# Rewriting the prologue of a selective-scan recurrence: loads on two queues, convolution taps from PSUM, rotary angles by small matmuls, fewer softplus operations

**Profile.** One profiled execution on the slowest core, in us unless ns is written; L12 is line 12 of the kernel. 1 busy time (PEld: TensorE's weight loads), 2 busy tenths in 40 slices (PEclk: granted clock), 3 DMA queues, 4 the chain that ended last, 5 costly groups with the idle time before them and its releaser, 6 DMA issues.

```text
span 825.7 us, 10446 instructions
## 1 busy us (share of the span) xinstructions
PE 658.9 (80%) x3440; PEld 430.7 (52%) x3441; DVE 534.1 (65%) x918; ACT 344.5 (42%) x458; POOL 166.5 (20%) x116
## 2 busy tenths in 40 slices
PE   1443766668589999976889999998725999999983
PEld 1111222224568888873344444434524888888872
DVE  3479999996985566645656767642464665556634
ACT  1244544455333333323325444454104556655630
POOL 0710655554910000000000000000002322222200
PEclk9965999999589999988759999999756999999996
DMA  4100000002001121002000000001803911111004
GB/s 92 38 0 0 0 0 0 0 0 77 25 1 39 42 72 38 13 0 102 0 1 1 1 2 1 2 1 57 310 0 117 327 60 38 35 35 38 26 19 159
DMA packets 32186, 36.59 MB, mean 44 GB/s; under 512 B 6761, under 2 KB 28508, under 8 KB 32156
## 3 DMA queue, kind: packets, MB, share of 16 engines
q1 hardware_dynamic: 29948, 30.16, 11.3%
q0 software_dynamic: 2208, 6.03, 2.3%
HBM read 31.08 MB, written 5.11 MB: 44 GB/s over the span
## 4 chain that ended last, share of the span: by engine, by line
PE 65%; DVE 17%; issue 8%; POOL 4%; DMA 2%; ACT 2%; SPq 1%; DVEq 0%; POOLq 0%; ACTq 0%
PE ps L712 10%; PE ps L1559 10%; PE ps L1544 8%; PE ps L1023 7%; PE ps L724 6%; PE ps L999 5%; DVE arena_high L323 5%; PE ps L1046 4%; POOL arena_high L442 3%; PE ps L1553 2%; PE ps L987 2%; DMA posT<-in_fside_BxSx 2%; DVE arena L271 2%; DVE xn L179 2%; PE ps L1057 1%
## 5 line engine op out<-in xcount | busy, mean ns | idle before, releaser
L1173 DVE TENSOR_REDUCE arena<-ps 128x2 f32<-128x512 f32 x128 | 82.5, 686 | 47.8 <-PE ps L999 47.7
L712 PE MATMUL ps<-xr,gu_r 128*128 128x512 f32 x384 | 95.0, 405 | 7.2 <-DVE gu_r L638 3.9
L999 PE MATMUL ps<-arena 32*128 32x512 f32 x256 | 97.5, 706 | 3.2 <-DVE arena L1173 3.2
L1132 ACT ACTIVATE arena_high<-ps 128x1024 f32<-128x1024 f32 x64 | 65.5, 1023 | 82.8 <-PE ps L1030 79.5
L1649 DVE TENSOR_TENSOR up_r<-arena,up_r 128x1024 fp32r<-128x1024 f32 x46 | 56.2, 1224 | 65.2 <-ACT up_r L1601 65.2
L1559 PE MATMUL ps<-arena,arena_high 128*128 x368 | 85.0, 385 | 2.3 <-ACT arena_high L1611 2.3
L184 POOL TENSOR_TENSOR rstd<-vareps,minushalf 128x8 f32<-128x8 f32 x4 | 8.5, 2133 | 387.5 <-DVE vareps L174 387.5
L712 PEld LDWEIGHTS ps<-xr,gu_r 128*128 128x128 f32 x384 | 74.0, 196 | 23.2 <-DVE gu_r L638 4.0
L389 PE MATMUL ps<-arena_high,ident 128*128 128x512 f32 x128 | 61.9, 606 | 24.9 <-POOL arena_high L442 24.9
L1023 PE MATMUL ps<-arena 32*128 32x512 f32 x256 | 77.8, 671 | 0.5 <-DVE arena L1191 0.5
L1559 PEld LDWEIGHTS ps<-arena,arena_high 128*128 128x128 f32 x368 | 69.4, 193 | 11.3 <-issue 2.5
(11 more groups left out here) (282 smaller groups left out, 1067.4 us busy)
## 6 DMA issues: line engine op xcount, KB each, us to landing
arena<-in_L_ffn_w SPq DMA_DIRECT2D x16, 1024.0 KB, 7.9
arena<-in_L_ffn_Wg SPq DMA_DIRECT2D x8, 256.0 KB, 2.9
arena<-in_L_ffn_Wu SPq DMA_DIRECT2D x8, 256.0 KB, 3.5
arena<-in_L_ffn_Wd SPq DMA_DIRECT2D x8, 256.0 KB, 2.7
X<-in_x SPq DMA_DIRECT2D x1, 1024.0 KB, 6.3
xn_d<-xn SPq DMA_DIRECT2D x1, 1024.0 KB, 4.9
xn<-y_d SPq DMA_DIRECT2D x2, 512.0 KB, 4.4
xnT<-y_d SPq DMA_DIRECT2D x2, 512.0 KB, 6.6
```

The lines of the kernel that those rows point to most:

```text
L712: mm = nc.tensor.matmul(ps[:, 2 * f + g, :], gu_r[:, slot, wp, g, c, f * P:(f + 1) * P], xr[:, xp, c, th * 512:(th + 1) * 512], start=(c = ...
L999: nc.tensor.matmul(ps[:, ring_bank(n), :], group(qT, r)[:, un, q0:q0 + P], group(km, r)[:, un, b, 2 * jp:2 * jp + 2, :].rearrange("p j k - ...
L1132: nc.scalar.activation(probs[:, o % 2, kc, half, :, :, :].rearrange("p r j q -> p (r j q)"), ps[:, 2 * (p % 2):2 * (p % 2) + 2, :].rearran ...
L1173: v.tensor_reduce(out, ps[:, ring_bank(n), :].rearrange("p (j k) -> p j k", j=2), AX.X, ALU.max, negate=True).then_inc(T["ring"], 1)
```

**Starting point.**

| | us |
|---|---|
| median of 3 runs | 829.92 (828.96 to 831.23) |
| the profiled execution's own time | 827.53 |
| its span | 825.7 |
| busy TensorE matmul | 658.9 (80%) |
| busy VectorE | 534.1 (65%) |
| busy ScalarE | 344.5 (42%) |
| busy GpSimd | 166.5 (20%) |

**Task.**

```python
x = x + tanh(g_xattn[0]) * ssm(ctx_1024, layernorm(x), ...)
x = x + tanh(g_ffn[0]) * ffn0(layernorm(x), ...)
x = x + tanh(g_xattn[1]) * attention(layernorm(x), ctx_1024, pos, pos, ...)
x = x + tanh(g_ffn[1]) * ffn1(layernorm(x), ...)

def ssm(hidden_states, z, ...):            # DM=128, DI=256, DS=16, DC=4, DR=8
    x = einsum('ed,bld->bel', in_proj_w, hidden_states)
    xc = causal depthwise convolution of x with conv_w, 4 taps
    u = silu(xc + conv_b)
    x_dbl = einsum('ke,bel->bkl', x_proj_w, u)
    dt_lo, Bm, Cm = x_dbl[:, :DR], x_dbl[:, DR:DR + DS], x_dbl[:, DR + DS:]
    delta = softplus(einsum('er,brl->bel', dt_proj_w, dt_lo) + dt_proj_b)
    A = -exp(A_log)
    # over l: state = state * exp(delta A) + (delta u) B;  y = sum_n state C
    y = (y + D * u) * silu(z)              # z is layernorm(x), read as [b, DI, L]
    return swapaxes(y, 1, 2)

# angles of the attention, base 10000, two position axes:
ang = pos[..., :, None] * freqs; cos(ang), sin(ang)
```

**Change tried.** Loads: SyncE's queue keeps the identity, the input projection, the context (now in two halves), `x_w`, `dt_w`, X and `before`; ten small loads are issued by ScalarE. Each group has a semaphore of its own. The bias of `dt_proj` is loaded as a ninth row of `dt_wT`, against a row of ones in `dt_lo`. Convolution: ScalarE writes the last tap from PSUM, VectorE adds the three others, reading the projection in PSUM; the padded copy is gone. Angles: positions are loaded as eight rows without a transpose, and sixteen small products with one-row frequency matrices replace two wide ones, behind the input projection. Softplus: the maximum reads PSUM and is joined with the subtraction, 1 + exp moves to ScalarE, one table set serves Exp and Ln. B and C: the three-way bf16 split reads PSUM and has five operations in place of seven. The gate Silu normalizes X itself (scale and bias by token), so the first scaled LayerNorm is left out, and it comes before the sines.

```diff
-    freq = np.zeros((2, P), np.float32)
+    freq = np.zeros((NT, 2, NT, P), np.float32)
...
-        freq[(p // 4) % 2, p] = np.float32(10000.0) ** np.float32(-((p // 2) % 2) / 2)
+        for t in range(NT):
+            freq[t, (p // 4) % 2, t, p] = np.float32(10000.0) ** np.float32(-((p // 2) % 2) / 2)
...
+        freq = du[0:NT, :, :].rearrange("p e n -> p (e n)").rearrange("p (a t n) -> p a t n", a=2, t=NT)
...
         def ssm_dve(dve):
-            nc.vector.memset(xpad[:, :, :, 0:DC - 1], 0.0).then_inc(S["zero"], 1)
+            nc.vector.memset(dt_lo[:, :], 1.0).then_inc(S["zero"], 1)
...
-            nc.vector.tensor_copy(in_wT[:, :], ps[:, 4, 0:256]).then_inc(S["wTc"], 1)
+            nc.vector.tensor_copy(in_wT[:, :], ps[:, 6, 0:256]).then_inc(S["wTc"], 1)
+            dve.wait_ge(S["wT"], 2)
             for k in range(2):
-                src = ps[:, 5, k * 64:k * 64 + 40]
+                src = ps[:, 7, k * 64:k * 64 + 40]
...
-            nc.vector.tensor_copy(dt_wT[:, :], ps[0:DR, 6, 0:256]).then_inc(S["wTc"], 1)
-            dve.wait_ge(ld_const, 16 * 4)
+            nc.vector.tensor_copy(dt_wT[0:DR, :], ps[0:DR, 7, 256:512]).then_inc(S["wTc"], 1)
+            dve.wait_ge(ld_rows, 16)
+            nc.vector.tensor_copy(rows_bf[:, :, :], rows[:, :].unsqueeze(2).to_broadcast([96, 32, P])).then_inc(S["rows"], 1)
+            dve.wait_ge(ld_cols, 16 * 3)
...
             for e in range(2):
-                nc.vector.tensor_scalar(diag[:, e, :], ident[:, :], cols[:, e, DC + 2:DC + 3], None,
+                x_in = ps[:, 4 + 2 * e:6 + 2 * e, :].rearrange("p a n -> p (a n)").rearrange("p (b l) -> p b l", b=BATCH)
+                o = conv[:, e, :].rearrange("p (b l) -> p b l", b=BATCH)
+                dve.wait_ge(S["tap"], e + 1)
+                for k in range(DC - 1):
+                    back = k + 1
+                    if k:
+                        dve.wait_ge(S["conv"], 3 * e + k)
+                    nc.vector.scalar_tensor_tensor(o[:, :, back:], x_in[:, :, 0:SEQ - back],
+                                                   cols[:, e, DC - 1 - back:DC - back], o[:, :, back:],
+                                                   ALU.mult, ALU.add).then_inc(S["conv"], 1)
+            for e in range(2):
+                nc.vector.tensor_scalar(diag[:, e, :], ident[:, :], cols[:, e, DC + 1:DC + 2], None,
...
-            nc.vector.tensor_copy(rows_bf[:, :, :], rows[:, :].unsqueeze(2).to_broadcast([96, 32, P])).then_inc(S["rows"], 1)
...
-            for e in range(2):
-                dve.wait_ge(S["xpad"], 2 * e + 2)
-                o = conv[:, e, :].rearrange("p (b l) -> p b l", b=BATCH)
-                for k in range(DC):
-                    if k:
-                        dve.wait_ge(S["conv"], DC * e + k)
-                        nc.vector.scalar_tensor_tensor(o, xpad[:, e, :, k:k + SEQ], cols[:, e, k:k + 1], o,
-                                                       ALU.mult, ALU.add).then_inc(S["conv"], 1)
-                    else:
-                        nc.vector.tensor_scalar(o, xpad[:, e, :, 0:SEQ], cols[:, e, 0:1], None,
-                                                ALU.mult).then_inc(S["conv"], 1)
-            ln_scale(dve, 0)
...
-            hi, lo = (c_sb[0:96, k, :].bitcast(BF16)[:, 0:TOK] for k in range(2))
-            dve.wait_ge(S["bc_cp"], 2)
-            nc.vector.tensor_copy(hi, bc[:, 0, :]).then_inc(S["bc_r"], 1)
-            nc.vector.tensor_copy(bc3[0:32, :], bc[0:32, 0, :]).then_inc(S["bc3"], 1)
+            dve.sem_inc(L["xn"], NT)
...
+            x_dbl = ps[0:96, 0:2, :].rearrange("p a n -> p (a n)")
+            dve.wait_ge(S["xdbl_ps"], 2)
+            nc.vector.tensor_copy(bc3[:, :], x_dbl).then_inc(S["bc_r"], 1)
...
-            nc.vector.tensor_tensor(bc[:, 1, :], bc[:, 0, :], hi, ALU.subtract).then_inc(S["bc_r"], 1)
+            nc.vector.tensor_tensor(bc[:, :], x_dbl, bc3[:, :], ALU.subtract).then_inc(S["bc_r"], 1)
...
-            nc.vector.tensor_copy(lo, bc[:, 1, :]).then_inc(S["bc_r"], 1)
-            nc.vector.tensor_copy(bc3[32:64, :], bc[32:64, 1, :]).then_inc(S["bc3"], 1)
+            nc.vector.tensor_copy(bc3[64:96, :], bc[64:96, :]).then_inc(S["bc_r"], 1)
+            nc.vector.tensor_copy(bc3[32:64, :], bc[32:64, :]).then_inc(S["bc3"], 1)
...
-            nc.vector.tensor_tensor(bc[:, 2, :], bc[:, 1, :], lo, ALU.subtract).then_inc(S["bc_r"], 1)
-            dve.wait_ge(S["bc_r"], 4)
-            nc.vector.tensor_copy(bc3[64:96, :], bc[64:96, 2, :]).then_inc(S["bc3"], 1)
...
-            for e in range(2):
-                dve.wait_ge(S["v"], e + 1)
-                nc.vector.tensor_scalar(delta[:, e, :], conv[:, e, :], 0.0, None, ALU.max).then_inc(S["plus"], 1)
-                dve.wait_ge(S["exp"], e + 1)
-                nc.vector.tensor_scalar(dBu[:, e, :], t_exp[:, e, :], 1.0, None, ALU.add).then_inc(S["plus"], 1)
-                dve.wait_ge(S["plus"], 4 * e + 2)
+            nc.vector.tensor_tensor(bc3[64:96, :], bc[64:96, :], bc3[64:96, :], ALU.subtract).then_inc(S["bc3"], 1)
...
+            for k, e in enumerate((1, 0)):
+                v_ps = ps[:, 4 + 2 * e:6 + 2 * e, :].rearrange("p a n -> p (a n)")
+                dve.wait_ge(S["w"], k + 1)
...
-                dve.wait_ge(S["plus"], 4 * e + 3)
-                nc.vector.tensor_tensor(delta[:, e, :], delta[:, e, :], h[:, e, :], ALU.subtract).then_inc(S["plus"], 1)
-                dve.wait_ge(S["plus"], 4 * e + 4)
-                dve.wait_ge(S["log"], e + 1)
+                dve.wait_ge(S["plus"], 2 * k + 1)
+                nc.vector.scalar_tensor_tensor(delta[:, e, :], v_ps, 0.0, h[:, e, :],
+                                               ALU.max, ALU.subtract).then_inc(S["plus"], 1)
+                dve.wait_ge(S["plus"], 2 * k + 2)
+                dve.wait_ge(S["log"], k + 1)
...
-                dve.wait_ge(S["delta"], e + 1)
-                dve.wait_ge(S["u"], e + 1)
+                dve.wait_ge(S["delta"], k + 1)
...
-                dve.wait_ge(S["du"], e + 1)
+                dve.wait_ge(S["du"], k + 1)
...
+            dve.wait_ge(L["rstd"], 1)
+            nc.vector.scalar_tensor_tensor(shift[:, :], meanvar[:, :, 0], -1.0, rstd[:, :],
+                                           ALU.mult, ALU.mult).then_inc(S["shift"], 1)
...
-                dve.wait_ge(S["sz"], e + 1)
+                dve.wait_ge(S["sz"], 4 * e + 4)
...
         def ssm_pe(pe):
-            pe.wait_ge(ld_const, 16 * 4)
-            pe.wait_ge(ld_ssm, 16 * SSM_LOADS)
+            pe.wait_ge(ld_in, 32)
             for e in range(2):
-                nc.tensor.transpose(ps[:, 4, e * P:(e + 1) * P], in_w[:, e, :], ident[:, :])
-                nc.tensor.transpose(ps[:, 5, e * 64:e * 64 + 40], x_w[:, e * P:(e + 1) * P], ident[0:40, 0:40])
-                mm = nc.tensor.transpose(ps[0:DR, 6, e * P:(e + 1) * P], dt_w[:, e, :], ident[:, :])
+                mm = nc.tensor.transpose(ps[:, 6, e * P:(e + 1) * P], in_w[:, e, :], ident[:, :])
...
-            pe.wait_ge(ld_ctx, 16)
             for th in range(2):
+                pe.wait_ge((ld_ctx0, ld_ctx1)[th], 16)
...
-            angles_pe(pe)
...
-            pe.wait_ge(S["wTc"], 8)
+            pe.wait_ge(ld_w, 32)
             for e in range(2):
+                nc.tensor.transpose(ps[:, 7, e * 64:e * 64 + 40], x_w[:, e * P:(e + 1) * P], ident[0:40, 0:40])
+                mm = nc.tensor.transpose(ps[0:DR, 7, 256 + e * P:256 + (e + 1) * P], dt_w[:, e, :], ident[:, :])
+            mm.then_inc(S["wT"], 1)
...
+            pe.wait_ge(S["wTc"], 1)
+            for e in range(2):
+                if e:
+                    pe.wait_ge(S["wTc"], 6)
...
-            pe.wait_ge(S["u"], 2)
-            pe.wait_ge(T["red"], 1)
-            for th in range(2):
-                for k in range(2):
+            angles_pe(pe)
...
+            for k in range(2):
+                pe.wait_ge(S["u"], k + 1)
+                for th in range(2):
...
-                                          start=(k == 0), stop=(k == 1))
-                mm.then_inc(S["xdbl_ps"], 1)
+                                          start=(k == 0), stop=(k == 1), skip_group_check=True)
+                    if k:
+                        mm.then_inc(S["xdbl_ps"], 1)
+            pe.wait_ge(ld_b, 16)
...
-            for e in range(2):
+            for e in (1, 0):
...
-            pe.wait_ge(S["bc3"], 3)
+            pe.wait_ge(S["bc3"], 2)
...
+            pe.wait_ge(S["wTc"], 8)
             for e in (1, 0):
...
         def ssm_act(act):
...
-            act.wait_ge(ld_gate, 32 + 16)
-            nc.scalar.activation(tg[:, :], gates[:, :], ACT.Tanh).then_inc(set_up, 1)
-            act.wait_ge(ld_ssm, 16 * SSM_LOADS)
+            nc.scalar.preload_act_table(ACT.Exp)
+            for th in range(2):
...
+                nc.scalar.copy(ctxT[:, th * 512:(th + 1) * 512], ps[:, 2 + th, :]).then_inc(S["ctxT"], 1)
+            act.wait_ge(ld_cols, 16 * 3)
+            for e in range(2):
```

(191 more changed lines are left out.)

**Outcome.** The kernel now needs 3.4% less time.

| | before | after |
|---|---|---|
| median, us | 829.44 (828.63 to 831.23) | 802.27 (799.63 to 802.88) |
| ratio of the times | | 0.9663, 95% interval 0.9636 to 0.9691 |
| profiled execution: its time, its span | 827.53, 825.7 | 801.98, 800.2 |
| input projection starts | 27.90 | 9.08 |
| last tap of the convolution ends | 47.39 | 20.73 |

A forecast was written before the change was run, and what follows sets the result against it. The prologue's chain of waits was taken to gate the recurrence: the new chain sums to 39 us, plus 4 us for GpSimd's angles, 43 us against 75.3, a gain of 32 us. Predicted 798 us, range 793 to 805.

The forecast's parts named there:

- The projection stood behind the positions' load: Prologue: only the angles use the 15.23 us load, but TensorE meets them first, so the input projection begins at 27.90 us.
- The projection's start: Prologue: the input projection waits only for the first loads and ScalarE's ten load issues, and starts at 8 us.
- the first half of the projection: Prologue, input projection on TensorE: two of its four products, at the lower clock, take 3.5 us.
- The six taps of the convolution on VectorE: Prologue, convolution: six taps of 1.3 us, 7.8 us, replace eight operations that GpSimd's angle work stretched.
- GpSimd's angle work under softplus: Prologue, softplus: GpSimd's two TENSOR_TENSORs may cost VectorE 2 us each, 4 us more.
- The path through softplus: Prologue's end: dt 2 us, then seven ScalarE operations, 7.5 us, and four VectorE operations, 5 us.
- The recurrence itself is unchanged: Recurrence after the prologue: unchanged, with gate first on ScalarE and angle sines off the path, so nothing is given back.
- The way to a slower kernel: ScalarE's loads land late and angle work costs sixteen steps 2 us each: near 834 us; slower by over 0.3%: chance 0.02.

**Why the prediction was right, and where its sum was off.**

**The main cause.** The kernel became 27.2 us faster because the prologue that the recurrence waits for ended at 46.3 us in place of 75.3. Of these 29.0 us, 18.8 came before the input projection, which started at 9.1 us in place of 27.9. The recurrence and its tail gave 7.6 us back, which the forecast had not. The forecast was 798 us, 793 to 805; measured were 802.3 us.

**The projection stood behind the positions' load: right, and shown.** The forecast said that nothing but the angles needs that load, and that the projection waited for it only because TensorE took the angles first. With TensorE's angle products moved behind the projection and nothing else changed, the kernel before took 813.7 us, 15.1 us less, though the load took as long as ever. The trace of that run gives the rest of the account:

| us | before | order alone | changed |
|---|---|---|---|
| projection starts | 27.9 | 15.6 | 9.1 |
| from the projection's start to the last tap's end | 19.5 | 14.8 | 11.7 |
| from the last tap's end to the prologue's end | 27.9 | 30.9 | 25.6 |

The order takes 12.3 us from the start and 4.7 us from the convolution, which GpSimd's angle work no longer stretches, and pays 3.0 us for that work under the B and C split and softplus. The rest of the change takes 6.5 us from the start, since TensorE waits for two loads and not for all of them, 3.1 us from the convolution with six operations on VectorE in place of eight, and 5.3 us from softplus and the split. These three are read from the traces; the parts of the change behind them were not run one by one.

**The projection's start, put down at 8 us: 1.1 us too early.** The sum let ScalarE's ten load issues set it. In fact ScalarE was free at 6.9 us and TensorE set it: the second half of the context landed at 7.0 us, and the transposes of that half and of the small weights stood ahead of the projection until 9.1. With all the loads on SyncE's queue the kernel took 801.3 us, the same within the spread. The Trainium skill (Trainium Kernel Development and Optimization, Key Constraints) says that issuing from several engines concurrently only saves the sequencer's issue time; the trace agrees, and here even that time was not on the path, as the projection started at 7.6 us with one queue. The 1.1 us did not last: the first half of the projection took 2.7 us where 3.5 were put down, and the last tap ended at 20.7 us, against 20.4 by the sum.

**The six taps of the convolution on VectorE: right.** 7.8 us were put down, 7.71 measured.

**GpSimd's angle work under softplus: right in kind, 4 us put down, 5.3 measured.** Without GpSimd's six angle operations the stretch from the last tap took 20.3 us in place of 25.6 and the kernel 797.1 us. The sum counted GpSimd's two operations on two tensors alone, at 2 us each, and that fits: the cast and the softplus operation beside them took 2.0 us more each (2.72 in place of 0.68, 3.27 in place of 1.23). The operations on one tensor collide as well: a cast of 0.77 us without the angle work took 1.57 us beside one of them. The Trainium skill (GPSIMD Engine Reference, Specifications) says that GpSimd shares its SBUF interfaces with VectorE, with contention for VectorE instructions in a two-port mode or with two SBUF inputs. The trace agrees: the operation with two SBUF inputs took 3.27 us in place of 1.23, while one with an input in PSUM took 1.22 us with GpSimd busy under 1.05 us of it, and 1.22 us without the angle work. GpSimd ran an operation on one tensor there; none of its operations on two tensors fell beside such a one.

**The path through softplus: wrong, and cheap by luck.** The forecast put dt (the product that gives the argument of softplus) and seven operations of ScalarE on the path, 7.5 us, with four of VectorE behind them, 5 us. In the changed kernel neither dt nor any operation of ScalarE is on it after 25.1 us: VectorE's five operations of the B and C split, 8.8 us, and its eight of softplus and after, 12.3 us, follow each other without a gap. The forecast did not count the split at all, and by this chain shorter operations on ScalarE would not have ended the prologue sooner. With the angle work left out, dt is on the path, with three operations of ScalarE, 3.2 us, and eight of VectorE, 10.1 us; these 13.3 us are near the 12.5 put down, but with other work in them.

**"The recurrence itself is unchanged": this step failed.** Its instructions are the same, but the product on GpSimd took 2.35 us in place of 2.00, a settled step (one of the sixteen states) 6.97 us in place of 6.77, and the stretch from the prologue's end to the next block gave back 7.6 us. The change had shifted the SBUF buffers. With one operand of the product, `c_sb`, moved by eight bytes the product took 2.00 us again, and the kernel 797.2 us, 5.1 us less; with every operand of the product at its old address, 798.3 us. Both stand at the forecast's 798 us, and that is in part luck: with the eight bytes the prologue was 28.7 us shorter and not 32, and the blocks behind the first were 1.9 us shorter, which the forecast had not.

The eight traces fall into two groups. In the four with the product at 2.00 us the scans of channel group 1 span 102.8 to 103.6 us, and 15.0 to 15.5 us lie from the last of them to the next block; in the four with the product at 2.35 us it is 106.8 to 109.6 us and 17.2 to 17.4. TensorE's clock does not explain the scans: from 72 to 102 us the granted clock was 0.89 in the changed kernel and 1.00 with the operands moved back, but it was 0.99 in the kernel without the angle work and in the one with a single queue, whose scans span 109.6 and 107.8 us. In the tail the clock has a share. Ahead of the last eight products of the sums over states TensorE had stood idle for 2.6 to 2.7 us in place of 2.0, waiting for GpSimd, and these eight ran at the lower clock in part, in all four traces with the slow product and in none of the others. That the product's time brought the clock down was not tried by itself. The window from 162 us of the changed kernel and the one from 184 us of the kernel before (columns: window, length, busy us of PE, PEld, DVE, ACT, POOL, clock, DMA share, GB/s):

```profile
162.00:168.30 6.30, 5.53 (x8) 1.84 (x8) 0.35 (x2) 5.82 (x9) 2.98 (x2) 0.73 0.00 0
```

```profile
184.00:190.00 6.00, 3.97 (x8) 1.35 (x8) 1.79 (x1) 5.77 (x6) 3.76 (x2) 1.00 0.01 3
```

The same eight products took 5.53 us at 0.73 and 3.97 us at 1.00, of the levels 1.2 and 2.4 GHz a mixture and the upper one.

**The new load of the positions is needed where it stands.** Put back into the changed kernel on ScalarE's queue, the transposed load made it take 818.1 us, 15.8 us more. It did so by holding ScalarE in the issue of its next load for 15.2 us, and not by landing late. The Trainium skill (DMA: Bandwidth & Descriptors, Rules for kernel authors) says that a strided or non-contiguous last dimension is lowered to one descriptor per element; the trace agrees, with 31,932 packets in that run and 29,910 in the changed kernel, 2,022 more for a load of 2,048 numbers.

**The way to a slower kernel** was the loads landing late on ScalarE's queue with the angle work inside the recurrence. Neither came: GpSimd's reduction of the angles ended at 38.1 us, ahead of the recurrence at 46.3. The 834 us put down for that way do not follow from its terms: sixteen times 2 us against a gain of 32 us gives 830.

**What to carry to other kernels.**

Ask of each instruction on an in-order engine whether what stands behind it needs what it waits for: moving two products behind four others, without touching the load that they waited for, gave 15.1 of 27.2 us. A load of many small pieces is to be kept off the queue of an engine that computes. An engine's operations can be shortened in vain when another engine's follow each other without a gap, so look whose work the chain is made of before counting on them. After any change of buffers compare the mean time of instructions that were not touched; where one of GpSimd's has changed, move an operand by a few bytes before looking for another reason.

**What the runs showed of the hardware that was not expected.**

A product of two tensors on GpSimd (128x1024 float32) took 2.35 us or 2.00 us by where its operands start: with one operand 16 bytes past the other, modulo 64, 2.35 us in all 32 executions, in four kernels; with 24 bytes, 2.00 us, in four others. Moving that one operand by eight bytes and nothing else was enough. Whether its own start counts or the distance between the two was not told apart, and other distances were not tried.

The form of an operation on one tensor (TENSOR_SCALAR, 128x1024 float32) on GpSimd mattered more. Its line before, with a subtraction of a constant and a multiplication:

```profile
L917 POOL TENSOR_SCALAR arena<-arena x1: 3700/3700/3700, 30.2 to 30.2; 128x1024 f32<-128x1024 f32 x1
```

and after, with the addition of the negative constant and the same multiplication:

```profile
L917 POOL TENSOR_SCALAR arena<-arena x1: 1047/1047/1047, 27.5 to 27.5; 128x1024 f32<-128x1024 f32 x1
```

In the kernel before, VectorE was idle for the first 2.0 of the 3.70 us, so its work is not the reason. Nor is the address: with the buffers back where they lay before, the new form took 1.04 us. A multiplication alone took 3.63 us before, and with an addition of 0.0 behind it 1.37 us after. Neither pair was tried in a kernel that changed nothing else.
